# TensorE instead of the DMA queue transposes the gathered rows of every expert tile; GpSimd gathers a tile's weights one step later

## Chip, cores and metric

One Trainium2 chip, one core of it. The metric is device time in microseconds (us) of the whole kernel, the median of several runs. Before the change three runs gave 538.67, 538.12 and 536.75 us: the median is 538.12.

## What is computed

Rows of 256 numbers (8 sequences of 512, so 4096 rows) go through a linear recurrence with a projection, a residual and a layer norm, and then through a mixture of experts: 8 experts, each row uses the two with the largest router logits. The reference, cut to the second half, which is what the change touches:

```python
logits = jnp.einsum('nc,ec->ne', xf, router_w)
probs = jax.nn.softmax(logits, axis=-1)
top_w, top_i = jax.lax.top_k(probs, TOP_K)
top_w = top_w / jnp.sum(top_w, axis=-1, keepdims=True)
comb = jnp.einsum('nk,nke->ne', top_w, jax.nn.one_hot(top_i, E, dtype=xf.dtype))
h = jax.nn.gelu(jnp.einsum('nc,ech->enh', xf, w1), approximate=False)
y = jnp.einsum('enh,ehc->enc', h, w2)
out = jnp.einsum('ne,enc->nc', comb, y)
x = _layernorm(x + out)
```

w1 is 256 by 1024 and w2 is 1024 by 256 for each expert.

## The kernel before, in words

The kernel has three parts. Up to about 100 us it loads x, does the recurrence and the first norm, computes the routing, and stores the normed rows twice in DRAM: `xs_rows` in fp32, and `xh_rows` in fp16 as a high and a low half beside each other (512 fp16 numbers a row). From about 107 to 499 us it works through **expert tiles**: a tile is 256 rows that go to one expert, in two halves of 128 (SUB = 2). The program has 39 tile places (NJ), of which this input uses 36. The rest is the final norm.

A tile j goes through these stages. Buffers of most stages are double (u = j mod 2):

- **gather** (GpSimd, L474): two indirect DMAs fetch the tile's 256 rows from `xh_rows` into `xg[u]`. From tile 2 on it waits until tile j-2 has been transposed out of the same buffer.
- **transpose_g** (SyncE's DMA queue, L384): two DMA transposes turn `xg[u]` into `xgT[u]`, channels on partitions. It waits for the gather and for the up matmuls of tile j-2. Tile 0 is the exception: TensorE transposes it by 8 matmuls against an identity (L603) and ScalarE copies the result (L738).
- **up** (TensorE, L607): 48 matmuls of 256 columns into PSUM banks 0 to 3.
- **gelu** (ScalarE, L744): 4 activations into `g`; **split** (VectorE, L1005) turns each into a high and a low fp16 part.
- **down** (TensorE, L625): 48 matmuls of 256 columns into banks 6 and 7. It needs the tile before to have left these banks (`ys_ready`).
- **gather_w** (GpSimd, L484): two indirect DMAs fetch the rows' routing weights into `wsl[u]`, from `w_rows`, which is stored late in the routing (L381).
- **copy_y** (ScalarE, L752): scales the result by `wsl`, into `ys[u]`; **scatter** (GpSimd, L494) adds it to `xs_rows` by two indirect DMAs.

`skewed` (L42) sets the order on each engine. It takes a list of (lag, stage), and in step s it issues for each entry the stage of tile s - lag, in the order of the list: first straight-line steps, then a loop, then steps guarded by the number of tiles used. TensorE has `[(1, up), (2, down)]`, so it does up(s-1), down(s-2). GpSimd has `[(0, gather), (3, scatter), (1, gather_w)]`.

Expert weights are split into high and low fp16 while the first tiles already run: ScalarE's `split_high` (L720) and VectorE's `split_low` (L968, the instruction is L970), one expert a step for steps 0 to 6. The first of VectorE's waits for `first_out`, a semaphore that GpSimd raises behind the first gather.

Of the kernel before, what the change touches and what calls it, by code (L numbers as in the profile page):

```python
# [30 lines left out]
P = 128  # L31
# [44 lines left out]
def build(nc, x, a, b, w_out, b_out, router_w, w1, w2, out, xh_rows, xs_rows, w_rows):  # L76
# [31 lines left out]
    with ExitStack() as ctx:  # L108
# [3 lines left out]
        def sem(name):  # L112
            return ctx.enter_context(nc.semaphore(name))

        def pair(name, n=2):
            return [sem(f"{name}{u}") for u in range(n)]
# [13 lines left out]
        bank = [ctx.enter_context(nc.psum_tensor(f"bank{i}", [P, 512], F32)) for i in range(2)]  # L130
        pool6 = ctx.enter_context(nc.psum_tensor("pool6", [P, RB, 512], F32))
        bank += [pool6[:, i, :] for i in range(RB)]
        firstT = [bank[5 + q].bitcast(F16).rearrange("p (c t) -> p c t", c=4 * DC) for q in range(2)]

        wbuf = [sb(f"wbuf{m}", [P, E + 1, WE], F32) for m in range(2)]
        spare = [w[:, 0, :] for w in wbuf]
# [151 lines left out]
        rank_done = sem("rank_done")  # L288
        onehot_ready = sem("onehot_ready")
        place_done = sem("place_done")  # L290
        first_out = sem("first_out")
        firstT_done = sem("firstT_done")
        route_ready = sem("route_ready")
        tables_ready = sem("tables_ready")
        wab_ready = sem("wab_ready")
        w_stored = sem("w_stored")
        dump_ready = sem("dump_ready")
        xg_loaded = pair("xg_loaded")
        xgT_ready = pair("xgT_ready")
        wsl_loaded = pair("wsl_loaded")  # L300
        up_done = sem("up_done")
        gelu_done = sem("gelu_done")
# [14 lines left out]
        def apart(eng, semaphore, value):  # L317
            eng.wait_ge(semaphore, value)
            eng.sem_inc(passed, 1)
# [13 lines left out]
        @block.sync  # L333
        def _(sp):
            def load_x(c):
                if c >= XR:
                    sp.wait_ge(xT_done, 2 * (c - XR) + 2)
                sp.dma_start(xin[c % XR], x_c[c]).then_inc(x_loaded[c % XR], 16)

            def load_w(m, e, loaded):  # L340
                place = wbuf[m][:, e + 1, :].rearrange("p (c n) -> p c n", c=w_c[m].shape[2])
                sp.dma_start(place, w_c[m][e]).then_inc(loaded[e], 16)

            def store_xs(c):
                sp.wait_ge(norm_done, FT * (c + 1))
                sp.dma_start(xs_c[c], xs[c % SR]).then_inc(xs_stored[c % SR], 16)

            def store_xh(c):
                sp.wait_ge(lo_done, c + 1)
                sp.dma_start(xh_c[c], xhl[c % HR]).then_inc(xh_stored[c % HR], 16)  # L350

            load_x(0)
            load_x(1)
            sp.wait_ge(wo_loaded, 16)
            load_x(2)
            load_w(0, 0, w1_loaded)
            for c in range(XR, B):
                load_x(c)
                load_w(0, c - XR + 1, w1_loaded)
                load_w(1, c - XR, w2_loaded)  # L360
                if c > XR:
                    store_xs(c - XR - 1)
                    store_xh(c - XR - 1)
            load_w(0, B - XR + 1, w1_loaded)
            for c in range(B - XR - 1, B):
                store_xs(c)
                store_xh(c)
                if c == B - XR - 1:
                    load_w(0, E - 1, w1_loaded)
                elif c == B - XR:  # L370
                    load_w(1, E - 3, w2_loaded)
            for r in range(HR):
                sp.wait_ge(xh_stored[r], 16 * (B // HR))
            load_w(1, E - 2, w2_loaded)
            for r in range(SR):
                sp.wait_ge(xs_stored[r], 16 * (B // SR))
            load_w(1, E - 1, w2_loaded)
            sp.wait_ge(wab_ready, 1)
            with nc.allow_non_contiguous_dma(reason="runs of four weights"):
                for k in range(K):  # L380
                    sp.dma_start(w_rows[k * N:(k + 1) * N, :].rearrange("(c p i) o -> p c (i o)", c=B, p=P),  # L381
                                 wab[:, k, :].rearrange("p (c i) -> p c i", i=FT)).then_inc(w_stored, 16)

            def transpose_g(j, u, half):  # L384
                if isinstance(j, int) and j == 0:
                    return
                apart(sp, xg_loaded[u], 32 * (half + 1))
                if later(j):
                    apart(sp, up_done, 4 * (j - 1))
                for q in range(SUB):  # L390
                    sp.dma_start_transpose(xgT[u][:, :, q * P:(q + 1) * P], xg[u][:, q, :]
                                           ).then_inc(xgT_ready[u], 16)

            sp.wait_ge(route_ready, 1)
            skewed(sp, NJ, [(0, transpose_g)], last=LAST, there=tiles_used(sp))

            for c in range(B):
                for by in f_out:
                    sp.wait_ge(by, c + 1)
                sp.dma_start(out_c[c], of[:, c * FT:(c + 1) * FT, :]).then_inc(f_stored, 16)  # L400
            sp.wait_ge(f_stored, 16 * B)

        @block.gpsimd
        def _(pool):
# [68 lines left out]

            def gather(j, u, half):  # L474
                if j >= 2:
                    pool.wait_ge(xgT_ready[u], 32 * half)
                for q in range(SUB):
                    nc.gpsimd.indirect_dma_start(  # L478
                        out=xg[u][:, q, :], out_offset=None, in_=xh_rows, in_offset=column(0, j, q)
                        ).then_inc(xg_loaded[u], 16)  # L480
                if isinstance(j, int) and j == 0:
                    pool.sem_inc(first_out, 1)

            def gather_w(j, u, half):  # L484
                if j == 0:
# [23 lines left out]
            pool.wait_ge(tables_ready, 1)  # L509
            tiles = tiles_used(pool)  # L510
            pool.wait_ge(route_ready, 1)
            skewed(pool, NJ, [(0, gather), (3, scatter), (1, gather_w)], first=NJ - LAST, last=LAST, there=tiles)
            pool.wait_ge(y_added, tiles * 32)
            pool.sem_inc(all_added, 1)

# [8 lines left out]
        def _(pe):  # L524
# [51 lines left out]

            def sum_squares(m):
                pe.wait_ge(sq_done, (m + 1) * E)
                pe.matmul(bank[4][:, m * E:(m + 1) * E], ones32, sq[:, m, :], start=True, stop=True
                          ).then_inc(sum_done, 1)  # L580

            pe.wait_ge(consts_made, 1)
# [3 lines left out]
            pe.matmul(ranks, from16[:, :], flat(both), start=True, stop=False)  # L586
            pe.matmul(ranks, ones16[:, :], flat(incl), start=False, stop=True).then_inc(rank_done, 1)

            pe.wait_ge(norm_done, NT - 5)
            sum_squares(0)  # L590
            for h in range(NPART):
                pe.wait_ge(onehot_ready, h + 1)
# [2 lines left out]
                                     start=(h == 0 and n == 0), stop=(h == NPART - 1 and n == NH - 1))  # L595
            last.then_inc(place_done, 1)


            pe.wait_ge(norm_done, NT)
            pe.wait_ge(xg_loaded[0], 32)  # L600
            for q in range(SUB):
                for dc in range(2 * DC):
                    last = pe.transpose(firstT[q][:, dc, :], xg[0][:, q, dc * P:(dc + 1) * P], ident16[:, :])  # L603
                last.then_inc(firstT_done, 1)
            sum_squares(1)

            def up(j, u, half):  # L607
                e = pe.value_load(expert[0:1, bass.ds(j, 1)], min_val=0, max_val=E - 1)
                pe.wait_ge(w_ready, e * 2 + 1)
                if not isinstance(j, int) or j >= 1:  # L610
                    pe.wait_ge(gelu_done, 4 * j)
                pe.wait_ge(xgT_ready[u], 32 * (half + 1))
                for hc in range(HC):
                    o = bank[hc // 2][:, (hc % 2) * SL:(hc % 2 + 1) * SL]
                    for dc in range(DC):
                        x_hi, x_lo = xgT[u][:, dc, :], xgT[u][:, DC + dc, :]
                        w_hi = w16(0, e, dc * H + hc * P, P)
                        w_lo = w16(0, e, WE + dc * H + hc * P, P)
                        pe.matmul(o, w_hi, x_hi, start=(dc == 0), stop=False)  # L619
                        pe.matmul(o, w_hi, x_lo, start=False, stop=False)  # L620
                        last = pe.matmul(o, w_lo, x_hi, start=False, stop=(dc == DC - 1))  # L621
                    if hc % 2 == 1:
                        last.then_inc(up_done, 1)
# [17 lines left out]
                last.then_inc(down_done, 1)  # L641

            pe.wait_ge(tables_ready, 1)
            skewed(pe, NJ, [(1, up), (2, down)], last=LAST, there=tiles_used(pe))

        @block.scalar
        def _(act):
# [85 lines left out]
            split_high(0, 0)  # L733
            for e in range(E - 2, E):
                square(1, e, w2_loaded)
            for q in range(SUB):
                act.wait_ge(firstT_done, q + 1)
                act.activation(xgT[0][:, :, q * P:(q + 1) * P], firstT[q][:, 0:2 * DC, :], ACT.Copy  # L738
                               ).then_inc(xgT_ready[0], 16)
            act.wait_ge(ws_ready, 2)  # L740
            act.wait_ge(dump_ready, 16)
            split_high(1, 0)
# [16 lines left out]
                                   ).then_inc(ys_ready, 1)  # L759

            def split_highs(s):
                for m in range(2):
                    split_high(m, s + 1)

            act.wait_ge(route_ready, 1)
            skewed(act, NJ, [(0, gelu), (None, split_highs), (1, copy_y)], first=E - 1,
                   last=LAST, there=tiles_used(act))

            act.wait_ge(all_added, 1)
# [23 lines left out]
        def _(dve):  # L793
# [113 lines left out]
            def weight_scale(m):  # L907
                dve.wait_ge(sum_done, m + 1)
                t, bits = top[:, m:m + 1], 0x7F800000
                link(dve.tensor_reduce(t, bank[4][:, m * E:(m + 1) * E], AX.X, ALU.max))  # L910
                link(dve.tensor_scalar(t, t, 2.0 ** -80, None, ALU.max))
                link(dve.tensor_scalar(half[:, m:m + 1], t.bitcast(I32), bits, 1, ALU.bitwise_and,
                                       ALU.logical_shift_right))
# [77 lines left out]
            dve.tensor_tensor(idx[:, 1, :], tok[:, :], vk[:, :], ALU.add)  # L991
            dve.tensor_tensor(idx[:, 2, :], tok[:, :], vd[:, :], ALU.add).then_inc(route_ready, 1)

            dve.wait_ge(first_out, 1)
            split_low(0, 0)
            weight_scale(1)
            link(dve.scalar_tensor_tensor(out=uny[:, :], in0=pow2[:, 0:1], scalar=16 * XS / S_TOP ** 2,
# [82 lines left out]
```

## Time and profile before

| what | value |
|---|---|
| median of 3 runs | 538.12 us |
| the profiled execution: its own time | 539.75 us |
| its span, first to last instruction | 537.9 us |
| TensorE busy | 459.3 us, 85% of the span |
| GpSimd busy | 328.9 us, 61% |
| VectorE busy | 310.0 us, 58% |
| ScalarE busy | 243.9 us, 45% |
| share of TensorE in the chain that ended last | 65% |
| TensorE's mean granted clock | 0.927 of 2.4 GHz |

How to read it: "busy" is the time in which an engine has at least one instruction running, and matmuls overlap in the pipeline, so that the sum of matmul durations is far over the span. The time from the start of one matmul to the start of the next is what counts there. The engines work in parallel, so a busy share says little of what another microsecond on that engine would cost; that is read from the stretch in which the work lies.

### The profile page before, as it was taken

Reading aid. Unit: us, or ns where it says so; the run is one execution under the profiler, and the core shown is the slowest. Engines: PE = TensorE matmul, PEld = TensorE weight load, DVE = VectorE, ACT = ScalarE, POOL = GpSimd, SP = SyncE. Lnnn points to the kernel's source line nnn. Section 1 sums busy time; section 2 is a strip of 40 time slices with the busy share of each in tenths; the row PEclk is TensorE's granted clock in tenths of the full one; section 3 lists DMA queues with packets and bytes.
Section 4 is the critical chain, followed back from the end, with each engine's and each line's share of the span. In section 5 each row is a group of like instructions: output and inputs, shape, how many; then the busy total and the mean of one; then the engine's idle time right before and its main releaser. Section 6 shows DMA issues by size and latency. Waiting matters only on the chain.

```text
span 537.9 us, 12415 instructions
## 1 busy us (share of the span) xinstructions
PE 459.3 (85%) x3869; PEld 410.5 (76%) x3870; DVE 310.0 (58%) x661; ACT 243.9 (45%) x378; POOL 328.9 (61%) x286
## 2 busy tenths in 40 slices
PE   4999925479998999999999999999999999999100
PEld 4999924357886888888888888888888888888100
DVE  2588889688986855534543553454355345433083
ACT  3577639875674733324323332432333243232064
POOL 4144532328888787766766777677677767746243
PEclk9999975579998999999999999999999999999755
DMA  8989964332344344534644453354445335432494
GB/s 302 346 275 407 405 260 172 103 23 55 66 78 79 59 72 84 78 65 72 90 66 77 77 81 68 68 90 66 75 74 86 68 69 89 68 62 26 77 387 199
DMA packets 73946, 66.76 MB, mean 124 GB/s; under 512 B 46520, under 2 KB 64448, under 8 KB 73920
## 3 DMA queue, kind: packets, MB, share of 16 engines
q1 hardware_dynamic: 55264, 42.77, 26.2%
q0 software_dynamic: 16128, 18.93, 22.6%
q10 hardware_dynamic: 2528, 4.73, 2.4%
q8 instruction: 14, 0.23, 0.2%
q14 instruction: 12, 0.10, 0.1%
HBM read 34.91 MB, written 22.32 MB: 106 GB/s over the span
## 4 chain that ended last, share of the span: by engine, by line
PE 65%; DVE 10%; ACT 7%; DMA 6%; issue 6%; POOL 5%; ACTq 1%; SPq 0%; POOLq 0%; DVEq 0%
PE pool L638 10%; PE pool L639 10%; PE pool L640 10%; PE bank L619 5%; PE bank L621 5%; PE bank L620 5%; PE pool L621 5%; PE pool L620 5%; PE pool L619 5%; ACT wbuf L782 2%; POOL wsl L490 2%; POOL arena L478 2%; DMA w_rows<-wab 1%; POOL xs_rows L503 1%; DMA arena<-xh_rows,idx 1%
## 5 line engine op out<-in xcount | busy, mean ns | idle before, releaser
L1012 DVE TENSOR_SCALAR arena<-arena,hs 128x512 f16<-128x512 f32 x144 | 70.5, 490 | 158.0 <-ACT arena L749 154.5
L503 POOL DMA_INDIRECT xs_rows<-arena,idx x72 | 117.5, 1632 | 67.5 <-ACT arena L758 48.5
L638 PE MATMUL pool<-wbuf,arena 128*128 x576 | 157.0, 273 | 1.1 <-issue 1.1
L639 PE MATMUL pool<-wbuf,arena 128*128 x576 | 157.0, 273 | 0.0
L640 PE MATMUL pool<-wbuf,arena 128*128 x576 | 157.0, 273 | 0.0
L1014 DVE SCALAR_TENSOR_TENSOR arena<-arena,hs 128x512 f16<-128x512 f32 x144 | 108.2, 752 | 5.2
L490 POOL DMA_INDIRECT wsl<-w_rows,idx x72 | 85.1, 1181 | 33.2 <-issue 21.3
L478 POOL DMA_INDIRECT arena<-xh_rows,idx x72 | 79.9, 1109 | 37.1 <-issue 21.6
L758 ACT ACTIVATE arena<-pool,wsl 128x256 f32<-128x256 f32 x72 | 30.2, 471 | 145.8 <-PE pool L640 145.8
L619 PE MATMUL bank<-arena,wbuf 128*128 128x256 f16 x288 | 81.1, 282 | 7.7 <-DMA arena<-arena 7.0
L621 PE MATMUL bank<-arena,wbuf 128*128 128x256 f16 x288 | 81.1, 282 | 0.0
L620 PE MATMUL bank<-arena,wbuf 128*128 128x256 f16 x288 | 80.9, 281 | 0.0
L621 PE MATMUL pool<-arena,wbuf 128*128 128x256 f16 x288 | 78.5, 273 | 0.0
L620 PE MATMUL pool<-arena,wbuf 128*128 128x256 f16 x288 | 78.5, 273 | 0.0
L619 PE MATMUL pool<-arena,wbuf 128*128 128x256 f16 x288 | 78.5, 273 | 0.0
L749 ACT ACTIVATE arena<-pool,unz 128x512 f32<-128x512 f32 x72 | 49.5, 687 | 44.8 <-PE pool L621 44.8
L749 ACT ACTIVATE arena<-bank,unz 128x512 f32<-128x512 f32 x72 | 49.5, 688 | 42.6 <-PE bank L621 42.4
L638 PEld LDWEIGHTS pool<-wbuf,arena 128*128 128x128 f16 x576 | 56.4, 98 | 8.2 <-issue 1.5
L639 PEld LDWEIGHTS pool<-wbuf,arena 128*128 128x128 f16 x576 | 56.4, 98 | 6.6
L640 PEld LDWEIGHTS pool<-wbuf,arena 128*128 128x128 f16 x576 | 56.4, 98 | 6.5
L970 DVE SCALAR_TENSOR_TENSOR wbuf<-wbuf,ws 128x2048 f16<-128x2048 f32 x16 | 37.0, 2349 | 4.8 <-ACT wbuf L723 4.2
L619 PEld LDWEIGHTS bank<-arena,wbuf 128*128 x288 | 29.1, 101 | 13.1 <-issue 9.1
(160 smaller groups left out, 594.5 us busy)
## 6 DMA issues: line engine op xcount, KB each, us to landing
wbuf<-L_ffn_w SPq DMA_DIRECT2D x16, 1024.0 KB, 10.5
arena<-L_attn_x SPq DMA_DIRECT2D x8, 512.0 KB, 5.3
xh_rows<-wbuf SPq DMA_DIRECT2D x8, 512.0 KB, 7.8
wbuf<-xs_rows ACTq DMA_DIRECT2D x8, 512.0 KB, 7.6
out<-wbuf SPq DMA_DIRECT2D x8, 512.0 KB, 3.4
xs_rows<-arena SPq DMA_DIRECT2D x4, 512.0 KB, 11.3
xs_rows<-wbuf SPq DMA_DIRECT2D x4, 512.0 KB, 10.4
arena<-xh_rows,idx POOLq DMA_INDIRECT x72
```

Source lines behind the costliest of these rows:

```text
L478: nc.gpsimd.indirect_dma_start(out=xg[u][:, q, :], out_offset=None, in_=xh_rows, in_offset=column(0, j, q)).then_inc(xg_loaded[u], 16)
L490: nc.gpsimd.indirect_dma_start(out=wsl[u][:, q:q + 1], out_offset=None, in_=w_rows, in_offset=column(1, j, q)).then_inc(wsl_loaded[u], 16)
L503: nc.gpsimd.indirect_dma_start(out=xs_rows, out_offset=column(2, j, q), in_=ys[u][:, q, :], in_offset=None, compute_op=ALU.add).then_inc(y ...
L619: pe.matmul(o, w_hi, x_hi, start=(dc == 0), stop=False)
L620: pe.matmul(o, w_hi, x_lo, start=False, stop=False)
L621: last = pe.matmul(o, w_lo, x_hi, start=False, stop=(dc == DC - 1))
L638: pe.matmul(o, hh[u][:, hc, c], w_hi, start=(hc == 0), stop=False)
L639: pe.matmul(o, hh[u][:, hc, c], w_lo, start=False, stop=False)
L640: last = pe.matmul(o, hl[u][:, hc, c], w_hi, start=False, stop=(hc == HC - 1))
L749: act.activation(g[:, q, :], bank[q][:, :], ACT.Gelu, scale=unz[:, 0:1]).then_inc(gelu_done, 1)
L1012: dve.tensor_scalar(hi, g[:, q, :], hs[:, 0:1], None, ALU.mult).then_inc(hh_done, 1)
L1014: dve.scalar_tensor_tensor(out=lo, in0=g[:, q, :], scalar=hs[:, 0:1], in1=hi, op0=ALU.mult, op1=ALU.subtract).then_inc(h_ready, 1)
```

## The change

1. DMA transposes are gone, with their stage on SyncE's queue. TensorE gets a stage `transpose_g` for every tile: 8 transposes of 128 by 128 fp16 (two halves by four chunks) into PSUM banks 4 and 5 (`gT`). In TensorE's list it stands between up and down: step s is now up(s-1), transpose_g(s), down(s-2). It waits for the gather and for ScalarE's copy of the tile before.
2. ScalarE gets `copy_xg`, two copies from PSUM into `xgT[u]` for each tile, behind gelu: step s is now gelu(s-1), copy_xg(s), a weight split in steps 1 to 7, copy_y(s-2). ScalarE's list is numbered by a step more than before, so the split of expert e stands behind the gelu of tile e-1 as before.
3. up waits for `xgT_copied` in place of the DMA's semaphore. gather waits for `xgT_done`, TensorE's transposes of tile j-2.
4. GpSimd's list is `[(0, gather), (2, gather_w), (3, scatter)]`: the weights of tile s-2 are fetched in step s, between gather and scatter.
5. The first `split_low` waits for the landing of the first gather (`xg_loaded[0]`, 32) in place of `first_out`. The sums of squares (`sum_squares`) move to banks 2 and 7, and the second now stands ahead of the first transposes.

```diff
-            def transpose_g(j, u, half):
-                if isinstance(j, int) and j == 0:
-                    return
-                apart(sp, xg_loaded[u], 32 * (half + 1))
-                if later(j):
-                    apart(sp, up_done, 4 * (j - 1))
-                for q in range(SUB):
-                    sp.dma_start_transpose(xgT[u][:, :, q * P:(q + 1) * P], xg[u][:, q, :]
-                                           ).then_inc(xgT_ready[u], 16)
-            skewed(sp, NJ, [(0, transpose_g)], last=LAST, there=tiles_used(sp))
...
             def gather(j, u, half):
                 if j >= 2:
-                    pool.wait_ge(xgT_ready[u], 32 * half)
+                    pool.wait_ge(xgT_done, SUB * (j - 1))
...
-            skewed(pool, NJ, [(0, gather), (3, scatter), (1, gather_w)], first=NJ - LAST, last=LAST, there=tiles)
+            skewed(pool, NJ, [(0, gather), (2, gather_w), (3, scatter)], first=NJ - LAST, last=LAST, there=tiles)
...
+            def transpose_g(j, u, half):
+                if not isinstance(j, int) or j >= 1:
+                    pe.wait_ge(xgT_copied, SUB * j)
+                pe.wait_ge(xg_loaded[u], 32 * (half + 1))
+                for q in range(SUB):
+                    for dc in range(2 * DC):
+                        last = pe.transpose(gT[q][:, dc, :], xg[u][:, q, dc * P:(dc + 1) * P], ident16[:, :])
+                    last.then_inc(xgT_done, 1)
...
-                pe.wait_ge(xgT_ready[u], 32 * (half + 1))
+                pe.wait_ge(xgT_copied, SUB * (j + 1))
...
-            skewed(pe, NJ, [(1, up), (2, down)], last=LAST, there=tiles_used(pe))
+            skewed(pe, NJ, [(1, up), (0, transpose_g), (2, down)], last=LAST, there=tiles_used(pe))
...
+            def copy_xg(j, u, half):
+                if isinstance(j, int) and j == 0 and half == 0 and copied[0]:
+                    return
+                copied[0] = True
+                for q in range(SUB):
+                    act.wait_ge(xgT_done, SUB * j + q + 1)
+                    act.activation(xgT[u][:, :, q * P:(q + 1) * P], gT[q][:, 0:2 * DC, :], ACT.Copy
+                                   ).then_inc(xgT_copied, 1)
...
-            skewed(act, NJ, [(0, gelu), (None, split_highs), (1, copy_y)], first=E - 1,
+            skewed(act, NJ, [(1, gelu), (0, copy_xg), (None, split_highs), (2, copy_y)], first=E,
...
-            dve.wait_ge(first_out, 1)
+            dve.wait_ge(xg_loaded[0], 32)
             split_low(0, 0)
```

What the change moves, first on GpSimd's queue, from the first expert tile on. Before, a row `arena<-xh_rows` is a gather, `wsl<-w_rows` a gather of weights and `xs_rows<-arena` a scatter:

```order
L478 DMA arena<-xh_rows,idx 128x512 x4
L490 DMA wsl<-w_rows,idx 128x1 x2
L478 DMA arena<-xh_rows,idx 128x512 x2
L490 DMA wsl<-w_rows,idx 128x1 x2
L478 DMA arena<-xh_rows,idx 128x512 x2
L503 DMA xs_rows<-arena,idx 4352x256 x2
L490 DMA wsl<-w_rows,idx 128x1 x2
```

The same place of the changed kernel:

```order
L464 DMA arena<-xh_rows,idx 128x512 x6
L474 DMA wsl<-w_rows,idx 128x1 x2
L464 DMA arena<-xh_rows,idx 128x512 x2
L474 DMA wsl<-w_rows,idx 128x1 x2
L487 DMA xs_rows<-arena,idx 4352x256 x2
L464 DMA arena<-xh_rows,idx 128x512 x2
L474 DMA wsl<-w_rows,idx 128x1 x2
L487 DMA xs_rows<-arena,idx 4352x256 x2
```

Three tiles are gathered ahead of the first gather of weights, where it was two, and every later gather of weights stands behind one more gather than before.

Then ScalarE's queue from the first tile's copy on. Before (L738 is the copy of tile 0's transposes, L749 gelu, L723 split_high, L758 copy_y):

```order
L738 ACTIVATE arena<-pool 128x4x128 x2
L723 ACTIVATE wbuf<-wbuf,ws 128x2048
L322 TENSOR_LOAD used
L322 ISA x2
L749 ACT_TABLE_LOAD
L749 ACTIVATE arena<-bank,unz 128x512 x2
L749 ACTIVATE arena<-pool,unz 128x512 x2
L723 ACTIVATE wbuf<-wbuf,ws 128x2048 x2
L749 ACTIVATE arena<-bank,unz 128x512 x2
```

And after (L730 is copy_xg, L744 gelu, L709 split_high):

```order
L730 ACTIVATE arena<-pool 128x4x128 x2
L709 ACTIVATE wbuf<-wbuf,ws 128x2048
L321 TENSOR_LOAD used
L321 ISA x2
L744 ACT_TABLE_LOAD
L744 ACTIVATE arena<-bank,unz 128x512 x2
L744 ACTIVATE arena<-pool,unz 128x512 x2
L730 ACTIVATE arena<-pool 128x4x128 x2
L709 ACTIVATE wbuf<-wbuf,ws 128x2048 x2
L744 ACTIVATE arena<-bank,unz 128x512 x2
```

The copy of the next tile's transposes stands behind the last gelu of a tile and ahead of the weight splits.

## Rows read from the trace of the kernel before

**Rows 1.** Busy time by engine, 220 to 470 us; then clock, DMA share, GB/s

```profile
core 0: us, PE busy (x) PEld busy (x) DVE busy (x) ACT busy (x) POOL busy (x), PEclk, DMA share, GB/s
...
220.00:470.00 250.00, 250.00 (x2293) 224.08 (x2291) 118.79 (x192) 86.14 (x144) 175.25 (x143) 1.00 0.46 76
```

**Rows 2.** Timeline of TensorE: first up matmul of two tiles, 21 tiles apart

```profile
241.38 0.27 PE L619 MATMUL bank<-arena,wbuf 128*128 128x256 f16 x1
...
461.45 0.27 PE L619 MATMUL bank<-arena,wbuf 128*128 128x256 f16 x1
```

**Rows 3.** Chain of waits: who waited for whom, us, times, longest

```profile
ACT arena L758 <- PE pool L640: 145.8, 36, 5.7
...
POOL xs_rows L503 <- ACT arena L758: 48.5, 27, 4.0
...
PE bank L619 <- DMA arena<-arena: 7.0, 3, 3.3
```

**Rows 4.** Timeline of TensorE, 105 to 166 us: first transposes, and waits

```profile
105.52 1.01 PE L603 MATMUL pool<-ident,arena 128*128 128x128 f16 x8 [7.18 <-DMA arena<-xh_rows,idx]
106.33 0.54 PE L579 MATMUL pool<-sq,wbuf 128*128 128x8 f32 x2
107.58 0.39 PE L619 MATMUL bank<-arena,wbuf 128*128 128x256 f16 x1 [0.71 <-ACT arena L738]
...
114.69 0.27 PE L621 MATMUL pool<-arena,wbuf 128*128 128x256 f16 x1
118.22 0.28 PE L619 MATMUL bank<-arena,wbuf 128*128 128x256 f16 x1 [3.26 <-DMA arena<-arena]
...
131.59 0.28 PE L619 MATMUL bank<-arena,wbuf 128*128 128x256 f16 x1 [1.05 <-DMA arena<-arena]
...
163.09 0.27 PE L640 MATMUL pool<-wbuf,arena 128*128 x1
...
166.04 0.28 PE L619 MATMUL bank<-arena,wbuf 128*128 128x256 f16 x1 [2.69 <-DMA arena<-arena]
```

**Rows 5.** TensorE in short stretches: length, busy, (matmuls), clock, DMA share, GB/s

```profile
22.40:23.30 0.90, 0.90 (x10) 1.00 1.02 352
...
107.60:111.60 4.00, 4.00 (x19) 0.50 0.24 8
118.90:121.90 3.00, 3.00 (x16) 0.50 0.01 0
166.50:169.50 3.00, 3.00 (x16) 0.50 0.19 52
```

**Rows 6.** Timeline of TensorE at 22 us: fp32 transposes and the next matmul

```profile
22.43 1.04 PE L531 MATMUL bank<-ident,arena 128*128 128x128 f32 x8
23.30 0.74 PE L545 MATMUL pool<-wbuf,arena 128*128 128x264 f32 x2
```

**Rows 7.** Groups by line and shape, TensorE's weight loads: busy, mean ns

```profile
L638 PEld LDWEIGHTS pool<-wbuf,arena 128*128 128x128 f16 x576 | 56.4, 98 | 8.2 <-issue 1.5
```

**Rows 8.** Timeline of ScalarE: copies of tile 0, last gelu of tile 0

```profile
106.20 1.08 ACT L738 ACTIVATE arena<-pool 128x512 f16<-128x512 f16 x2 [1.92 <-PE pool L603]
...
115.00 0.69 ACT L749 ACTIVATE arena<-pool,unz 128x512 f32<-128x512 f32 x1 [0.62 <-PE pool L621]
```

**Rows 9.** Timeline of VectorE and GpSimd, 100 to 105 us

```profile
100.42 2.35 DVE L970 SCALAR_TENSOR_TENSOR wbuf<-wbuf,ws 128x2048 f16<-128x2048 f32 x1
...
101.61 2.01 POOL L478 DMA_INDIRECT arena<-xh_rows,idx  x1 [0.30 <-issue]
...
103.92 0.95 POOL L478 DMA_INDIRECT arena<-xh_rows,idx  x1 [0.30 <-issue]
```

**Rows 10.** The costliest groups, GpSimd's: busy, mean ns of one, idle before

```profile
L503 POOL DMA_INDIRECT xs_rows<-arena,idx x72 | 117.5, 1632 | 67.5 <-ACT arena L758 48.5
...
L490 POOL DMA_INDIRECT wsl<-w_rows,idx x72 | 85.1, 1181 | 33.2 <-issue 21.3
L478 POOL DMA_INDIRECT arena<-xh_rows,idx x72 | 79.9, 1109 | 37.1 <-issue 21.6
```

**Rows 11.** The chain that ended last, at 156 us

```profile
156.03 2.91 DMA arena<-xh_rows,idx
```

More of the change, by code:

```diff
@@ L132, in build @@
         bank += [pool6[:, i, :] for i in range(RB)]
-        firstT = [bank[5 + q].bitcast(F16).rearrange("p (c t) -> p c t", c=4 * DC) for q in range(2)]
+        gT = [bank[4 + q].bitcast(F16).rearrange("p (c t) -> p c t", c=4 * DC) for q in range(2)]
         wbuf = [sb(f"wbuf{m}", [P, E + 1, WE], F32) for m in range(2)]
@@ L290, in build @@
         place_done = sem("place_done")
-        first_out = sem("first_out")
-        firstT_done = sem("firstT_done")
         route_ready = sem("route_ready")
@@ L298, in build @@
         xg_loaded = pair("xg_loaded")
-        xgT_ready = pair("xgT_ready")
+        xgT_done = sem("xgT_done")
+        xgT_copied = sem("xgT_copied")
         wsl_loaded = pair("wsl_loaded")
@@ L382, in _ @@
                                  wab[:, k, :].rearrange("p (c i) -> p c i", i=FT)).then_inc(w_stored, 16)
-            def transpose_g(j, u, half):
-                if isinstance(j, int) and j == 0:
-                    return
-                apart(sp, xg_loaded[u], 32 * (half + 1))
-                if later(j):
-                    apart(sp, up_done, 4 * (j - 1))
-                for q in range(SUB):
-                    sp.dma_start_transpose(xgT[u][:, :, q * P:(q + 1) * P], xg[u][:, q, :]
-                                           ).then_inc(xgT_ready[u], 16)
-            sp.wait_ge(route_ready, 1)
-            skewed(sp, NJ, [(0, transpose_g)], last=LAST, there=tiles_used(sp))
             for c in range(B):
@@ L480, in gather @@
                         ).then_inc(xg_loaded[u], 16)
-                if isinstance(j, int) and j == 0:
-                    pool.sem_inc(first_out, 1)
             def gather_w(j, u, half):
@@ L578, in sum_squares @@
                 pe.wait_ge(sq_done, (m + 1) * E)
-                pe.matmul(bank[4][:, m * E:(m + 1) * E], ones32, sq[:, m, :], start=True, stop=True
+                pe.matmul(bank[2 + 5 * m][:, 0:E], ones32, sq[:, m, :], start=True, stop=True
                           ).then_inc(sum_done, 1)
@@ L587, in _ @@
             pe.matmul(ranks, ones16[:, :], flat(incl), start=False, stop=True).then_inc(rank_done, 1)
-            pe.wait_ge(norm_done, NT - 5)
+            pe.wait_ge(norm_done, NT)
             sum_squares(0)
@@ L596, in _ @@
             last.then_inc(place_done, 1)
[L599 to L604, printed above, removed]
-            sum_squares(1)
+            sum_squares(1)
+            def transpose_g(j, u, half):
[6 more added lines that the diff above has]
+                    last.then_inc(xgT_done, 1)
             def up(j, u, half):
@@ L735, in _ @@
                 square(1, e, w2_loaded)
[L736 to L739, printed above, removed]
+            def copy_xg(j, u, half):
[6 more added lines that the diff above has]
+                                   ).then_inc(xgT_copied, 1)
+            copied = [False]
+            copy_xg(0, 0, 0)
             act.wait_ge(ws_ready, 2)
@@ L761, in split_highs @@
             def split_highs(s):
-                for m in range(2):
-                    split_high(m, s + 1)
+                if s:
+                    for m in range(2):
+                        split_high(m, s)
             act.wait_ge(route_ready, 1)
-            skewed(act, NJ, [(0, gelu), (None, split_highs), (1, copy_y)], first=E - 1,
+            skewed(act, NJ, [(1, gelu), (0, copy_xg), (None, split_highs), (2, copy_y)], first=E,
                    last=LAST, there=tiles_used(act))
@@ L909, in weight_scale @@
                 t, bits = top[:, m:m + 1], 0x7F800000
-                link(dve.tensor_reduce(t, bank[4][:, m * E:(m + 1) * E], AX.X, ALU.max))
+                link(dve.tensor_reduce(t, bank[2 + 5 * m][:, 0:E], AX.X, ALU.max))
                 link(dve.tensor_scalar(t, t, 2.0 ** -80, None, ALU.max))
```

## The prediction

> **What bounds the kernel now.** I read first the busy times by engine in the long middle stretch. From 220 to 470 us TensorE is busy for 250.00 of 250.00 us at a granted clock of 1.00, GpSimd for 175, VectorE for 119, ScalarE for 86 [rows 1]. So in that stretch TensorE alone sets the pace. The timeline gives the pace: the first up matmul of a tile starts at 241.38 and, 21 tiles on, at 461.45 us [rows 2]. That is 220.07 / 21 = 10.48 us a tile, and with 96 matmuls in a tile 0.109 us a matmul. There is no gap to fill in it.
>
> The chain of waits says where other engines stand. ScalarE waits 145.8 us for TensorE's down matmuls, GpSimd 48.5 us for ScalarE's copy of the results. TensorE waits for the DMA transposes 3 times in the whole kernel, 7.0 us in all [rows 3]. That is all the waiting which the removed transfers cause.
>
> The timeline shows the three places, all in the first six tiles [rows 4]: up(1) at 118.22 (3.26 idle), up(2) at 131.59 (1.05), up(5) at 166.04 (2.69). Two of the three are followed by a stretch at half clock. From 118.90 to 121.90 and from 166.50 to 169.50 the granted clock is 0.50, which is 1.2 GHz, and only 16 matmuls are busy in each, where 3.00 us at full pace hold 27. The idle 1.05 us is followed by none. The first up matmuls, 107.60 to 111.60, run at 0.50 too, after the long wait for the first gather [rows 5].
>
> **What the change adds.** Tile 0 is transposed on TensorE already. So 35 of 36 tiles get 8 new transposes each, 280 in all, between up and down, where TensorE has no gap. Their price: tile 0's 8 start at 105.52 and the next instruction starts at 106.33 [rows 4], 0.81 / 8 = 0.101 us each, the first of them a little shorter than the rest. That was ahead of 107.60, in the low clock. At full clock the trace has no fp16 transpose; it must be bounded.
>
> From below: half of 0.101 is 0.051. From above, the fp32 transposes at full clock: 8 from 22.43 to 23.30 [rows 6], clock 1.00 [rows 5], 0.109 each. These are the same shape with twice the bytes. I take half of them, 0.055, since it agrees with half of the half-clock row and the spacing of the large matmuls. 280 x 0.055 = **15.4 us**. The lower end is 280 x 0.051 = 14.3. The upper end is where the weight load of each transpose isn't hidden: the record of one load is 98 ns at full clock [rows 7], 280 x 0.098 = 27.4.
>
> The Trainium skill, "TensorE: Matmul & The Clock Gate", section "Back-to-back issue gap", says that a stream of weight load and matmul pairs with 128 columns sustains about 81 ns a pair, more than the columns alone take. By it the 280 transposes would cost 280 x 0.081 = 22.7 us (an estimate from that page), and the time would be 7 us above my forecast. No row here shows a pair of this kind at full clock; it stands on the side of the rival below, in which loads are not hidden.
>
> **The new wait of up.** up(s) now needs ScalarE's two copies: 1.08 us for both [rows 8], read as they were for tile 0. In the steady state they start when the last gelu leaves the engine, 0.9 us behind the last matmul of up(s-1), and end 2.0 us behind it. Between lie the transposes (0.44) and down(s-2), 48 x 0.109 = 5.2 us. So 3.6 us are to spare, and the copies cost nothing. They would cost if down were not there, which is so once: in step 1 there is no down. ScalarE has 164 of 250 us free [rows 1]; the 35 x 1.08 = 38 us go into these. Behind the copies ScalarE's weight splits (steps 1 to 7) start 1.1 us later, and VectorE's behind them; copy_y and split then end about 0.5 us later against their users, which have over 1 us to spare. I cost it at nothing.
>
> **What the change removes.** (a) up(1): its transposes came at 118.22, 3.53 us after the last matmul start at 114.69 [rows 4], 3.4 lost. Now: last gelu of up(0) starts 0.31 us behind that matmul (115.00 [rows 8]) and takes 0.6 of ScalarE, the copies 1.08, and some 0.1 to start: about 2.0 us from the last up matmul, of which the transposes fill 0.44. Idle is then 1.5, in place of 3.4: **-1.9**. (b) up(2) at 131.59: **-1.2** with the overhead, if the gather is in time. (c) up(5) at 166.04, 2.96 us behind the last matmul's start at 163.09 [rows 4]: **-2.85**. (d) The half clock behind (a) and (c): about 3.3 us each at half speed, so 1.7 lost each: **-3.4**. An idle time of 1.5 us lies between 1.05, which had no low clock behind it, and 3.26, which had; I take it as none, and +1.7 for the range.
>
> **Are the gathers in time?** The stall (c) came from GpSimd: the chain goes through a gather of tile 5 issued at 156.03 that landed 2.91 us later [rows 11], and then the DMA transposes. Now gather(2) no longer stands behind gather_w(0), which waits for `w_stored` until 117 us, and of the two entries ahead of gather(5) one gather_w is gone (2 x 1.18 [rows 10] and twice 0.3 between). So gather(5) comes 5 us earlier or more. A step of GpSimd is 2 x (1.63 + 1.18 + 1.11) = 7.8 us [rows 10] and six times 0.3 to issue, 9.6 us against TensorE's new 10.9. While VectorE splits weights two of its six are slower (2.01 in place of 0.95 [rows 9], and more), near 12 us a step, until step 7. The scatter of tile s-3 waits for the copy of its down. From the end of that down: copy 1.2, two scatters 3.9, two gathers 2.8, landing 1.8, so gather(s+1) is there 9.7 us later. It is needed behind up(s-1), transposes, down(s-2) and up(s), 16.1 us later: a reserve of 6.4 us. 1.2 us a step for 4 steps take 4.8 of it. It holds, narrowly.
>
> **The start.** The first split_low started at 100.42 beside the second gather, which took 2.01 us; alone one takes 0.95 [rows 9]. It now starts when the gather has landed: 101.61 + 0.95 + 1.8 (from the end of the second gather's issue, 103.62, to just before 105.52) = 104.4. It ends 2.35 later, 106.7. The second sum of squares and tile 0's transposes come at 104.4 to 105.8, copies until 106.7, so up(0) starts near 107.0 in place of 107.58: **-0.6**.
>
> **Sum.** 15.4 - 1.9 - 1.2 - 2.85 - 3.4 - 0.6 = **+5.45 us**. The end from the last down (499.3 us) to 537.9 is left as it is. Against the profiled execution's own 539.75 us that is 545.2; that execution was 1.63 us above the median of the runs, so I forecast 538.12 + 5.45 = **543.6 us**, 1.0% slower.
>
> **Rivals.**
> - *Loads not hidden.* Each transpose takes up to the 98 ns of a load. For it: the load's record is longer than the 0.055. Against it: at half clock the 8 run at 0.101, with loads of their own in between. 280 x (0.098 - 0.055) = 12.0 us more than the sum: 555.6 at the end, 549.6 in its middle. Chance 0.09.
> - *Gathers late, or the clock low again.* The reserve of GpSimd is used up in steps 4 to 7, and TensorE waits at transposes (now ahead of down, half a step earlier than up was). One such stall is what (c) was, 2.85 plus 1.7 of half clock; or the idle 1.5 us brings 1.7. 545.3 to 549.5. Chance 0.15.
> - *More comes back than I count.* If the three idle times went whole (3.4 + 1.2 + 2.85) and all three half-clock stretches (2.0 for the first, 1.7 for each other), that would be 12.85 us [rows 4, 5], with the start 13.45 against 15.4: +1.95, so 540.1, no change. It needs up(1) not to wait for its copies. Chance 0.05.
> - *Faster: the DMA transposes slow the matmuls.* A matmul of 256 columns takes 0.109 us, and 256 / 2.4 GHz is 0.107. If this 2 to 2.5 ns were the price of transposes that read and write SBUF beside it, all 3456 matmuls would give back 8.6 us with them, and the kernel would be at 535, 3 us faster. It decides from 1.6 ns a matmul on. Against it: at 22 us, long ahead of any DMA transpose, the fp32 transposes have the same 0.109 [rows 6]. Chance 0.03.
> - My forecast, 541.5 to 545.3: 0.68.
>
> **How the numbers follow.** The likeliest case gives the point, 543.6. The range takes in the forecast's case with its low bound of the price (14.3) and a gather landing a little sooner, the case of late gathers, and the nearer half of the unhidden loads: 541.0 to 550.0. About 0.5% (2.7 us) is what a measurement here tells from no change. Slower by over 0.5%: 0.68 + 0.15 + 0.09, less a little at the edge = 0.91; within: 0.06; faster: 0.03.
>
> **What would show it.** In the changed profile: 288 transposes with starts 0.055 us apart from tile 1 on, the step 10.92 us where it was 10.48, TensorE without a gap between 125 and 490 us, one idle of 1.5 us ahead of up(1), clock 1.00 from 112 on, ScalarE's new copies 38 us and none of them waited for past step 1, GpSimd still waiting for ScalarE ahead of its scatters. Wrong would be: a step of 11.1 or more (loads), a wait of TensorE for the gather, a low clock in the loop, or a step that is still 10.48.

## The result, and the profile after

The changed kernel takes 545.62 us (median of 4 runs, 544.98 to 546.15) against 537.88 us before (4 runs, 536.75 to 538.67). The ratio is 1.0141, 95% interval 1.0121 to 1.0162: 7.7 us slower. The forecast was 543.6 us, 5.45 slower, in a range of 541.0 to 550.0.

In the long middle stretch TensorE is full as before, now with more instructions of its own. Busy time by engine from 220 to 470 us of the changed kernel, columns as in [rows 1]:

```profile
220.00:470.00 250.00, 250.00 (x2382) 225.13 (x2381) 112.69 (x183) 104.29 (x183) 168.19 (x138) 1.00 0.30 48
```

ScalarE has gone from 86 to 104 us, with the copies. The DMA share has fallen from 0.46 to 0.30, with the DMA transposes, and nobody gains from that. The first up matmul of two tiles, 20 tiles apart, and what lies between up and down (timeline of TensorE, changed kernel):

```profile
225.84 0.27 PE L605 MATMUL bank<-arena,wbuf 128*128 128x256 f16 x1
...
230.97 0.27 PE L607 MATMUL pool<-arena,wbuf 128*128 128x256 f16 x1
231.08 0.61 PE L590 MATMUL pool<-ident,arena 128*128 128x128 f16 x8
231.53 0.27 PE L624 MATMUL pool<-wbuf,arena 128*128 x1
...
444.37 0.27 PE L605 MATMUL bank<-arena,wbuf 128*128 128x256 f16 x1
```

The step is 218.53 / 20 = 10.927 us, where it was 10.48 [rows 2]. The 8 transposes begin at 231.08 and down's first matmul at 231.53: 0.45 us, 0.056 us each, with no gap ahead or behind.

The start and the first tiles, which answer to [rows 4]: two waits of up are left of the four, both for ScalarE's copies (L730).

```profile
103.43 1.03 PE L590 MATMUL pool<-ident,arena 128*128 128x128 f16 x8 [0.26 <-issue]
105.41 0.39 PE L605 MATMUL bank<-arena,wbuf 128*128 128x256 f16 x1 [0.95 <-ACT arena L730]
112.73 0.61 PE L590 MATMUL pool<-ident,arena 128*128 128x128 f16 x8
114.83 0.28 PE L605 MATMUL bank<-arena,wbuf 128*128 128x256 f16 x1 [1.50 <-ACT arena L730]
```

up(1) now sees 1.50 us idle in place of 3.26. The waits at up(2) and up(5) are gone. The clock stays high behind up(1): stretches of TensorE in the changed kernel (length, busy, matmuls, clock, DMA share, GB/s).

```profile
105.40:107.90 2.50, 2.49 (x12) 0.50 0.20 59
107.90:110.00 2.10, 2.10 (x14) 0.58 0.62 70
115.00:119.00 4.00, 4.00 (x39) 1.00 0.11 33
```

So one half-clock stretch is left of three [rows 5]. What the forecast had not counted is a little later. Timeline of TensorE at tiles 7 and 8, and of GpSimd and VectorE ahead of it:

```profile
163.64 1.89 POOL L487 DMA_INDIRECT xs_rows<-arena,idx  x1 [0.30 <-issue]
...
167.58 4.62 DVE L966 SCALAR_TENSOR_TENSOR wbuf<-wbuf,ws 128x2048 f16<-128x2048 f32 x2 [1.55 <-ACT wbuf L709]
...
167.79 3.03 POOL L464 DMA_INDIRECT arena<-xh_rows,idx  x1 [0.31 <-issue]
171.13 1.92 POOL L464 DMA_INDIRECT arena<-xh_rows,idx  x1 [0.30 <-issue]
...
174.94 0.61 PE L590 MATMUL pool<-ident,arena 128*128 128x128 f16 x8
176.00 0.28 PE L624 MATMUL pool<-wbuf,arena 128*128 x1 [0.45 <-DVE arena L1010]
...
186.64 0.62 PE L590 MATMUL pool<-ident,arena 128*128 128x128 f16 x8
187.80 0.28 PE L624 MATMUL pool<-wbuf,arena 128*128 x1 [0.54 <-DVE arena L1010]
```

The gathers of tile 7 are issued beside VectorE's weight split (L966) and take 3.03 and 1.92 us, where the same instruction took 0.95 alone [rows 9]. The transposes start at 174.94, and down's first matmul comes 1.06 us behind their start, where it is 0.45 in the middle stretch. Tile 8 has the same: 1.16. These two steps last 11.78 and 11.80 us in place of 10.93, so 1.7 us in all. The trace of before loses 0.3 us at its tile 8 too, which leaves 1.4 as the difference.

**Where the 7.7 us come from**, each term worked out from the starts of TensorE's instructions in both traces:

| term | forecast | measured |
|---|---|---|
| 35 tiles' transposes | +15.4 | 35 x 0.446 = +15.6 |
| idle ahead of up(1) | -1.9 | -1.8 |
| idle ahead of up(2) | -1.2 | -1.2 |
| idle ahead of up(5) | -2.85 | -2.85 |
| half clock | -3.4 | -3.35 for the two stretches that are gone; the first one, which stays, is 0.1 longer |
| start of up(0) | -0.6 | -2.2 in the traces, of which 1.75 is chance and -0.4 the change (below) |
| late gathers, tiles 7 and 8 | 0 | +1.7, less 0.3 lost before = +1.4 |
| sum | +5.45 | +7.5 with -0.4 for the start |

The chance part: from 16 us on everything in the trace of before lies 1.5 to 1.75 us later than in the changed kernel's, far ahead of any line that was changed. That execution was slower than the median by about as much, as the forecast had noted. The change's own part is read from the start of the first gather to the first up matmul: 7.47, 7.46 and 7.40 us in the three traces without it (before, experiments 5 and 6), 7.04 or 7.05 in the six with it and with 8 transposes for tile 0. So it is worth 0.4 us.

### The profile page after: what moved, and what is told of

It is laid out like the page before. It is cut to its first block, busy times and chain, and to the rows that moved or that the text cites. A ratio compares the mean times of both kernels' runs of the same rounds, so it can differ in the third digit from the quotient of the medians.

```text
span 543.7 us, 12910 instructions
## 1 busy us (share of the span) xinstructions
PE 470.6 (87%) x4149; PEld 423.6 (78%) x4150; DVE 308.1 (57%) x661; ACT 277.7 (51%) x448; POOL 327.3 (60%) x286
## 4 chain that ended last, share of the span: by engine, by line
PE 72%; ACT 12%; DVE 8%; issue 4%; DMA 3%; ACTq 1%; POOL 0%; POOLq 0%; DVEq 0%
PE pool L624 11%; PE pool L626 11%; PE pool L625 11%; PE bank L605 6%; PE bank L606 6%; PE bank L607 6%; PE pool L607 6%; PE pool L605 6%; PE pool L606 6%; ACT wbuf L638 4%; PE pool L590 3%; ACT wbuf L778 2%; DMA xs_rows<-arena,idx 2%; DVE arena L802 1%; ACT arena L663 1%
## 5 line engine op out<-in xcount | busy, mean ns | idle before, releaser
L487 POOL DMA_INDIRECT xs_rows<-arena,idx x72 | 120.6, 1676 | 80.9 <-ACT arena L753 62.0
L464 POOL DMA_INDIRECT arena<-xh_rows,idx x72 | 85.2, 1184 | 38.2 <-DVE idx L983 15.5
L474 POOL DMA_INDIRECT wsl<-w_rows,idx x72 | 75.0, 1041 | 27.5 <-issue 21.3
L605 PE MATMUL bank<-arena,wbuf 128*128 128x256 f16 x288 | 79.5, 276 | 2.4 <-ACT arena L730 2.4
L606 PE MATMUL bank<-arena,wbuf 128*128 128x256 f16 x288 | 79.5, 276 | 0.0
L607 PE MATMUL bank<-arena,wbuf 128*128 128x256 f16 x288 | 79.4, 276 | 0.0
L744 ACT ACTIVATE arena<-pool,unz 128x512 f32<-128x512 f32 x72 | 49.5, 687 | 43.8 <-PE pool L607 43.8
L744 ACT ACTIVATE arena<-bank,unz 128x512 f32<-128x512 f32 x72 | 49.4, 688 | 35.0 <-PE bank L607 34.9
L966 DVE SCALAR_TENSOR_TENSOR wbuf<-wbuf,ws 128x2048 f16<-128x2048 f32 x16 | 37.0, 2347 | 11.5 <-ACT wbuf L709 7.4
L730 ACT ACTIVATE arena<-pool 128x512 f16<-128x512 f16 x72 | 38.8, 594 | 1.6 <-PE pool L590 1.6
```

The source lines that it names most:

```text
L464: nc.gpsimd.indirect_dma_start(out=xg[u][:, q, :], out_offset=None, in_=xh_rows, in_offset=column(0, j, q)).then_inc(xg_loaded[u], 16)
L474: nc.gpsimd.indirect_dma_start(out=wsl[u][:, q:q + 1], out_offset=None, in_=w_rows, in_offset=column(1, j, q)).then_inc(wsl_loaded[u], 16)
L487: nc.gpsimd.indirect_dma_start(out=xs_rows, out_offset=column(2, j, q), in_=ys[u][:, q, :], in_offset=None, compute_op=ALU.add).then_inc(y ...
L744: act.activation(g[:, q, :], bank[q][:, :], ACT.Gelu, scale=unz[:, 0:1]).then_inc(gelu_done, 1)
```

## Experiments

All times are medians. The first four kernels are compared with 8 runs of the kernel before (537.13 us), the others with 13 (537.63 us). Where a kernel is set against the changed kernel's 545.62 us, the difference of the medians and that of the ratios part by up to 1 us.

**1. Each transpose twice.**

```diff
-                    for dc in range(2 * DC):
+                    for dc in [*range(2 * DC)] * 2:
                         last = pe.transpose(gT[q][:, dc, :], xg[u][:, q, dc * P:(dc + 1) * P], ident16[:, :])
```

> The changed kernel with each of the 8 transposes of a tile done twice into the same place (same result): 288 more transposes. Theory (each transpose costs TensorE its own 0.0558 us because no gap covers it): step of a tile 10.93 + 0.45 = 11.37 us, the whole 545.6 + 16 = 561.6 us. Rival (the 0.45 us a tile is mostly a fixed price of a further stage: a wait and a refill of the queue): well under half of that, below 553 us.

Measured: 559.63 us, ratio 1.041 (1.0382 to 1.0439). That is 14 us above the changed kernel, and the first matmuls of two steps are 11.37 or 11.46 us apart in turn, 0.49 more on average. The price is per transpose, 0.056 to 0.061 us, not for the stage. The total falls 2 us short of the expected. In this trace the waits at tiles 7 and 8, 1.7 us, are gone: a longer step leaves the gathers more time.

**2. The changed kernel with GpSimd's old list.**

```diff
-            skewed(pool, NJ, [(0, gather), (2, gather_w), (3, scatter)], ...
+            skewed(pool, NJ, [(0, gather), (3, scatter), (1, gather_w)], ...
```

> The changed kernel with GpSimd's old list (gather, scatter, gather_w of tile s-1). Theory: the idle times of TensorE at tiles 7 and 8 come from GpSimd being slower while VectorE splits weights, and the order of its list matters little: idle there stays or gets worse, since a gather again stands behind the early gather_w that waits for the stored weights; 545 to 549 us, TensorE's step in the loop 10.93 as before. Rival (the new place of gather_w is what makes the gathers of tiles 7 and 8 late): the idle times go and it is 1.5 us faster, 544.1 us.

Measured: 553.07 us, ratio 1.0273 (1.0228 to 1.0317), 7.5 us above the changed kernel. Both expectations were wrong in size: without the new list TensorE waits for gathers again and again. Waits of TensorE by releaser in this kernel (us in total, times, longest), and two places of its timeline:

```profile
PE pool L590 <- DMA arena<-xh_rows,idx: 3.4, 5, 1.4
```

```profile
123.86 0.61 PE L590 MATMUL pool<-ident,arena 128*128 128x128 f16 x8 [1.38 <-DMA arena<-xh_rows,idx]
124.83 0.28 PE L624 MATMUL pool<-wbuf,arena 128*128 x1 [0.36 <-DVE arena L1010]
...
195.58 0.62 PE L590 MATMUL pool<-ident,arena 128*128 128x128 f16 x8 [1.07 <-DMA arena<-xh_rows,idx]
196.77 0.28 PE L624 MATMUL pool<-wbuf,arena 128*128 x1 [0.57 <-DVE arena L1010]
```

Six tiles' transposes come late (2, 4, 5, 6, 7 and 8). Each has a gap ahead of the transposes (0.3 to 1.65 us from start to start) and then one of 0.58 to 0.79 us ahead of down, where 0.056 is usual. So the new list is worth 7 to 7.5 us inside the change. The theory that the order matters little fell.

**3. Weight splits at half the pace.**

```diff
             def split_lows(s):
-                if s:
-                    for m in range(2):
-                        split_low(m, s)
+                if 0 < s <= 2 * (E - 1):
+                    split_low((s + 1) % 2, (s + 1) // 2)
```

(`split_highs` on ScalarE likewise, and both straight parts reach to step 16.)

> The changed kernel with the weight splits spread over 14 steps, one matrix a step in place of two (right for inputs in which no expert has too few tiles, as here). Theory: VectorE then slows GpSimd's issues half as much in a step, the gathers of tiles 7 and 8 are in time, TensorE's 1.5 us of idle there goes: 544.1 us, no gap in TensorE's train after tile 1 but the last. Rival (the idle comes from the order of GpSimd's list or from a program's passage into its loop at step 8): the idle stays, 545.6 us.

Measured: 544.87 us, ratio 1.0135 (1.0104 to 1.0167). In its trace there is no gap on TensorE between up(1) and the last down, and all steps from tile 1 on are 10.93 us. At tile 7, timelines of GpSimd and TensorE in this kernel (the two gathers are tile 7's, released by the transposes of tile 5):

```profile
115.48 0.28 PE L605 MATMUL bank<-arena,wbuf 128*128 128x256 f16 x1 [1.50 <-ACT arena L730]
...
154.06 1.22 POOL L464 DMA_INDIRECT arena<-xh_rows,idx  x1 [0.31 <-PE pool L590]
155.58 0.98 POOL L464 DMA_INDIRECT arena<-xh_rows,idx  x1 [0.30 <-issue]
...
175.36 0.61 PE L590 MATMUL pool<-ident,arena 128*128 128x128 f16 x8
```

Tile 7's gathers are issued as soon as their buffer is free, 1.22 and 0.98 us long, 13.7 us earlier than in the changed kernel's trace. So the traces put the idle at tiles 7 and 8 down to VectorE's splits beside GpSimd's issues. The edit also moves the step at which ScalarE's and VectorE's programs enter their loops, from 8 to 16, so it doesn't by itself rule out the rival of the passage into a loop. Against that rival stands the order of time: in the changed kernel the slow issues of tile 7's gathers end at 173.05 us, and VectorE's last split, which stands ahead of its loop, ends at 183.1. In time the difference, 0.75 us, is of the expected sign and half of the size, and the intervals of the two kernels overlap, so the time alone doesn't show it.

**4. TensorE transposes tiles 0 to 7 only.** From tile 8 on the DMA transposes of before are used; each of the waits has two forms.

```diff
+    KT = 8
...
+            def transpose_d(j, u, half):
+                if isinstance(j, int) and j < KT:
+                    return
+                apart(sp, xg_loaded[u], 32 * (half + 1))
+                apart(sp, up_done, 4 * (j - 1))
+                for q in range(SUB):
+                    sp.dma_start_transpose(xgT[u][:, :, q * P:(q + 1) * P], xg[u][:, q, :]
+                                           ).then_inc(xgT_ready[u], 16)
...
             def transpose_g(j, u, half):
+                if not isinstance(j, int) or j >= KT:
+                    return
...
-                pe.wait_ge(xgT_copied, SUB * (j + 1))
+                if isinstance(j, int) and j < KT:
+                    pe.wait_ge(xgT_copied, SUB * (j + 1))
+                else:
+                    pe.wait_ge(xgT_ready[u], 32 * (half + 1 - KT // 2))
```

> TensorE transposes tiles 0 to 7 only, DMA transposes tiles 8 and on, everything else as in the changed kernel. Theory: the gain of the change lies all in the first six tiles and its price is 0.446 us for each tile transposed on TensorE, so 28 tiles give back 12.5 us: 545.6 - 12.5 = 533.1 us, or up to 4 us more if the DMA transposes of tile 8 come late behind the late gathers. Rival (the DMA transposes slow something throughout, or the price isn't per tile): 538 us or above, no better than the kernel before.

Measured: 532.41 us, ratio 0.9913 (0.988 to 0.9946). 28 tiles less on TensorE gave back 13.2 us, 0.47 a tile (12.2 us and 0.44 by the ratios), and the kernel is faster than both. Its step in the middle is 10.48 us again: the DMA transposes slow nothing there. In this trace tile 7's transposes and down(5) were again late, by 0.2 and 0.5 us, and up(8), the first behind a DMA transpose, by 0.26.

**5. The kernel before once more.** No edit.

> The kernel before once more, unchanged. It asks how far the traced execution of before stands for the others. Theory: its start (everything from 16 us on came 1.5 to 1.75 us later than in the changed kernel's trace, ahead of anything that was changed) was chance, so another trace has its first transposes of tile 0 near 103.8 us, idles of 3.3, 1.1 and 2.7 us at up(1), up(2), up(5) again, and a span near 536 us. Rival (the start is part of the kernel): first transposes at 105.5 us, span 537.9 us. The ratio should be 1.00.

Measured: 538.67 us, ratio 1.0017 (0.9992 to 1.0042), span of the traced execution 536.1 us. The transposes of tile 0 come at 104.78, between the two values expected. The waits have another pattern. Waits of TensorE in this trace, and its timeline at the five places:

```profile
PE bank L619 <- DMA arena<-arena: 7.2, 5, 2.6
```

```profile
116.60 0.28 PE L619 MATMUL bank<-arena,wbuf 128*128 128x256 f16 x1 [2.65 <-DMA arena<-arena]
130.50 0.28 PE L619 MATMUL bank<-arena,wbuf 128*128 128x256 f16 x1 [1.58 <-DMA arena<-arena]
173.26 0.28 PE L619 MATMUL bank<-arena,wbuf 128*128 128x256 f16 x1 [0.65 <-DMA arena<-arena]
185.38 0.28 PE L619 MATMUL bank<-arena,wbuf 128*128 128x256 f16 x1 [1.46 <-DMA arena<-arena]
196.91 0.28 PE L619 MATMUL bank<-arena,wbuf 128*128 128x256 f16 x1 [0.88 <-DMA arena<-arena]
```

One wait of 2.69 us at up(5) [rows 4] has become three shorter ones at up(6), up(7) and up(8), with no half clock behind them. The sum is nearly the same: 7.2 us of waiting against 7.0 [rows 3]. These tiles too lie in the stretch in which VectorE splits. The two traces of one kernel show that the places of the waits, and with them the half clock behind up(5), change from run to run; two traces don't tell how often.

**6. The kernel before with GpSimd's new list alone.**

```diff
-            skewed(pool, NJ, [(0, gather), (3, scatter), (1, gather_w)], ...
+            skewed(pool, NJ, [(0, gather), (2, gather_w), (3, scatter)], ...
```

> The kernel before with GpSimd's new list alone; all transposes as before. Theory: the early gathers are what takes the idle times at up(2) and up(5) away, with the half clock behind the second: 1.2 + 2.85 + 1.7 = 5.75 us, so 537.1 - 5.75 = 531.4 us, and the idle at up(1) with its half clock stays. Rival (the DMA transposes themselves, 5 to 7 us from issue to landing, are what came late): up(2) or up(5) still waits, 535 us or above.

Measured: 532.56 us, ratio 0.9902 (0.9873 to 0.9932), 5.1 us faster than before. One wait is left, at up(1) (waits of TensorE, then its timeline, in this kernel):

```profile
PE bank L619 <- DMA arena<-arena: 2.6, 1, 2.6
```

```profile
117.50 0.28 PE L619 MATMUL bank<-arena,wbuf 128*128 128x256 f16 x1 [2.56 <-DMA arena<-arena]
```

So the reordering of one list, without one more transpose on TensorE, brings 5.1 of the 9.5 us that the change gives back. The DMA transposes were never what came late at up(2) and up(5): the gathers were.

**7. TensorE transposes tiles 0 and 1 only** (`KT = 2` in the kernel of experiment 4).

> TensorE transposes tiles 0 and 1 only, DMA transposes tiles 2 and on, the rest as in the changed kernel. Theory: one extra tile on TensorE (0.45 us) takes the long idle at up(1) and its half clock, the new order takes the others: 6 fewer tiles on TensorE than with tiles 0 to 7, so 532.4 - 6 x 0.446 = 529.7 us, if no DMA transpose comes late while VectorE splits weights. Rival (they do come late there: the reserve of GpSimd less the 5.5 us of a DMA transpose is near nothing): waits of up at tiles 5 to 8, 531 to 535 us.

Measured: 529.25 us, ratio 0.9852 (0.9822 to 0.9883), the fastest, 8.4 us under the kernel before. Timeline of TensorE, and its stretches behind up(1) and in the middle:

```profile
116.29 0.28 PE L626 MATMUL bank<-arena,wbuf 128*128 128x256 f16 x1 [1.50 <-ACT arena L751]
```

```profile
116.40:119.00 2.60, 2.60 (x25) 1.00 0.40 71
220.00:470.00 250.00, 250.00 (x2292) 1.00 0.45 75
```

The one transposed tile that matters is tile 1. Experiment 6 has the same list and lacks tile 1's transposes on TensorE (and the later first split): it is 3.3 us slower. In the traces 0.6 us of that is a longer gap ahead of up(1), 1.7 the half clock behind it and 0.4 the start. From tile 2 on the DMA transposes make TensorE wait once, by 0.24 us at up(8). The 6 tiles fewer than in experiment 4 are worth 3.2 us.

**8. The same with the splits at half the pace.**

> As the kernel with tiles 0 and 1 on TensorE, with the weight splits spread over 14 steps too. Theory (late gathers in steps 5 to 8 come from VectorE's splits beside GpSimd): no wait of up behind tile 1, 528.5 to 529.7 us, and whatever the kernel without the spread loses at tiles 5 to 8 is back. Rival (spreading does nothing, since the waits come from the landing time of DMA transposes): the same time as without it.

Measured: 529.59 us, ratio 0.9863 (0.9834 to 0.9891). No different from experiment 7, which had only a gap of 0.35 us from start to start at tile 8, where this one has none. Where hardly a wait is left the spread brings nothing in time, as both theories allowed: this run doesn't decide between them.

## Why the prediction was right, point by point

- **The number.** The measured +7.7 us lies in the range, 2.3 above the point. In part that was luck: 545.62 us lies 0.3 above the band of the forecast's own case (541.5 to 545.3), at the foot of the rival of late gathers (545.3 to 549.5), and that rival had been priced as one long stall, which did not come.
- **What bounds.** Right. TensorE was full in the middle stretch, and every instruction added to it there came out at the end. Experiment 1 adds the same again and pays the same again.
- **The price of a transpose.** 0.055 us taken, 0.056 measured. Half of the half-clock row was the right reading, and so was half of the fp32 row [rows 6]. The rival of unhidden loads is out: the loads' records stay at 99 ns in the changed kernel, and the transposes still come 0.056 apart. The 81 ns of the Trainium skill's page "TensorE: Matmul & The Clock Gate" (section "Back-to-back issue gap") don't hold for this stream of eight; the measurement decides.

```profile
L590 PEld LDWEIGHTS pool<-ident,arena 128*128 128x128 f16 x288 | 19.2, 99 | 1.7 <-issue 0.7 <-DMA arena<-xh_rows,idx 0.3
```

- **The new wait of up.** Right: 1.50 us idle at up(1), and none later.
- **Idle times and half clock.** Right in each size of that trace, and in the reading that 1.5 us idle brings no low clock. They were worth 9.2 us together. But "all the waiting which the removed transfers cause" was too kind to the transposes: the terms (b), (c) and the half clock behind (c) were 5.75 us, and 5.1 us come with the order of GpSimd's list alone (experiment 6). And they were the sizes of one trace: in experiment 5 the same kernel waited at other tiles, with one half-clock stretch fewer. TensorE's own transposes are needed only for tile 1.
- **Are the gathers in time?** This step failed: "It holds, narrowly." It didn't. I had a reserve of 6.4 us and a loss of 4.8 that adds up over four steps. That loss was even a little smaller: down(3) was over at 158.5 us, and its scatter was issued at 163.64 where 159.7 would have been in time, 3.9 us. But I had worked out the reserve with unslowed issues. From 163.64 to the start of tile 7's transposes at 174.94 are 11.3 us, where I had two scatters, two gathers and the landing in 8.5; the two gathers alone, 3.03 and 1.92 us in place of 1.11 each, make up 2.7 of the difference. 3.9 + 2.8 is more than 6.4. The price is 1.7 us, 1.4 more than before lost there, and it is the main difference between +5.45 and +7.7; the next is the start, 0.2.

This was the rival with a chance of 0.15, in a milder form: two waits too short to lower the clock. Its size also had a part that I had not priced.

When a tile's transposes have waited, down's first matmul is late too, by about 0.65 us. The profile names a split of VectorE as the releaser, but that split belongs to the next tile, whose down is a step away. I read it as TensorE's sequencer (PEldq in the profile), whose instructions have rows of their own. It loads the expert's number for down (L612, 0.30 us) before it can release down. In the steps that are in time this load starts 1.0 us ahead of the transposes; behind late ones it starts with them, at 175.0 and 186.8 against 174.94 and 186.64:

```profile
L612 PEldq TENSOR_LOAD <-expert x2: 299/300/300, 175.0 to 186.8; - x2
```

For tile 12, whose transposes start at 231.08, it is at 230.1:

```profile
L612 PEldq TENSOR_LOAD <-expert x1: 359/359/359, 230.1 to 230.1; - x1
```

The load comes late like this in all nine late tiles (two here, six in experiment 2, one in experiment 4). That the late load is what delays down is argued from this order, not shown: no run takes the load away.
- **The start.** Right in sign: -0.6 forecast, -0.4 measured.
- **The faster rival** (DMA transposes slow all matmuls) is out. With DMA transposes in the middle stretch (experiments 4 and 7) and without them, a matmul takes the same 0.109 us.

## What to carry to other kernels

Work that is moved onto the engine that is full costs its whole length in every step, while the waits it removes may be few: here 35 tiles paid 0.446 us each to remove waits that existed in the first tiles only. Look for the tile that waits, and move the work for that tile alone. When a change has two parts, try the cheap one alone first: the reordered list was 5.1 us of gain, hidden behind 15.6 us of cost.

## What the runs showed of the hardware that was not expected

- A wait of TensorE at its transposes cost more than the lateness: in all nine late tiles (six in experiment 2, two in the changed kernel, one in experiment 4) 0.52 to 0.73 us more passed between the transposes and down than usual. Behind a late up (experiment 5, up(6) to up(8)) nothing of the kind was lost.
- GpSimd's issue of a gather took 0.95 us alone [rows 9], and 3.03 and 1.92 us while VectorE ran its weight split (the rows of the changed kernel above). In the ten traces 54 gathers took over 1.25 us to issue, and each ran partly beside a weight split; of those that touched no split none took over 1.24 us. Of the 98 that touched one, 44 were not slow. The program makes neither engine wait for the other there, and no run shows what they share.
- TensorE's clock, by idle time ahead and the clock granted behind: 1.05, 1.46, 1.50 and 1.58 us left it at 1.00; 2.56, 2.65, 2.69 and 3.26 us were followed by half clock. No run set an idle time on purpose, and none fell between 1.58 and 2.56. The stretches behind such waits in the second trace of the kernel before and in the order-only kernel (the stretches of 0.58 and 0.62 reach past the return to full clock):

```profile
116.70:120.00 3.30, 3.30 (x19) 0.58 0.01 0
130.60:133.00 2.40, 2.40 (x23) 1.00 0.10 26
185.50:188.00 2.50, 2.50 (x24) 1.00 0.01 0
```

```profile
117.60:121.00 3.40, 3.40 (x21) 0.62 0.19 37
```

(The first fence is experiment 5, the second experiment 6.)
